# Two zero products instead of twelve ahead of TensorE's first real product

### Which function is being tuned?

```python
def _L0_xattn_ref(q, k, v, mask, ...):
    qp = relu(q @ Wq + bias_q)
    kp = relu(k @ Wk + bias_k)
    vp = relu(v @ Wv + bias_v)
    scores = relu(einsum('bqe,bke->bqk', qp, kp))
    logits = scores / sqrt(512) + mask
    return relu(einsum('bqk,bke->bqe', logits, vp))

def _L0_ffn_ref(x, w_gate, w_up, w_down):
    return einsum('bsh,dh->bsd', silu(x @ wg.T) * (x @ wu.T), wd)    # w/127 each

x = x + tanh(g_xattn) * _L0_xattn_ref(layernorm(x), ctx, ctx, mask, ...)
x = x + tanh(g_ffn) * _L0_ffn_ref(layernorm(x), ...)
```

### What was edited?

The constant WARM_UP goes from 12 to 2. The loop that it counts stands in TensorE's program, and nothing else reads it.

```diff
-    WARM_UP = 12
+    WARM_UP = 2
```

### What does the profiler show before the change?

How to read it: one execution, slowest core, us unless ns; L and a number is a source line. 1 busy time by engine, 2 the same in 40 slices (tenths; PEclk the granted TensorE clock), 3 DMA queues, 4 the chain that set the end, 5 groups by cost and what they waited for, 6 DMA issues and landing times.

```text
span 280.9 us, 2909 instructions; the slowest of 8 cores (278.9 to 280.9 us)
## 1 busy us (share of the span) xinstructions
PE 275.5 (98%) x1134; PEld 228.4 (81%) x1134; DVE 130.9 (47%) x211; ACT 95.9 (34%) x155; POOL 13.9 (5%) x21
## 2 busy tenths in 40 slices
PE   7999999999999999999999999999999999999995
PEld 6888888888888888878888888888888888888883
DVE  3554999976736161852435332331234322123234
ACT  4462513110235629591443322322121221212220
POOL 0135001107000000000000000000000000000000
PEclk9988888888888888888888888999999999999999
DMA  6999923555998000000000000000000400000004
GB/s 193 337 320 349 333 76 123 152 149 126 323 334 267 5 2 0 2 0 0 2 7 0 0 1 1 2 0 0 2 0 0 149 0 2 0 0 0 2 0 149
DMA packets 8198, 23.95 MB, mean 85 GB/s; under 512 B 736, under 2 KB 992, under 8 KB 8176
## 3 DMA queue, kind: packets, MB, share of 16 engines
q1 hardware_dynamic: 5264, 13.63, 14.7%
q0 software_dynamic: 2912, 10.03, 12.1%
HBM read 21.56 MB, written 2.10 MB: 84 GB/s over the span
## 4 chain that ended last, share of the span: by engine, by line
PE 91%; ACT 4%; DVE 2%; issue 1%; DVEq 0%; ACTq 0%
PE bank L856 32%; PE acc L869 8%; PE acc L870 8%; PE acc L706 5%; PE acc L707 5%; PE acc L708 5%; PE bank L706 4%; PE bank L707 4%; PE bank L708 4%; ACT bias_kv L397 3%; PE bank L754 3%; PE acc L793 2%; PE bank L799 2%; PE acc L803 1%; PE acc L802 1%; PE bank L803 1%
## 5 line engine op out<-in xcount | busy, mean ns | idle before, releaser
L856 PE MATMUL bank<-turned,gate_up 128*128 128x512 f32 x192 | 48.9, 412 | 0.0
L672 DVE TENSOR_TENSOR staged<-bank,staged 128x512 f32<-128x512 f32 x24 | 16.6, 692 | 68.4 <-PE bank L856 66.1
L856 PEld LDWEIGHTS bank<-turned,gate_up 128*128 128x128 f32 x192 | 38.9, 203 | 8.2 <-issue 0.3
L856 PE MATMUL bank<-shared,gate_up 128*128 128x512 f32 x192 | 45.1, 389 | 0.0
L856 PEld LDWEIGHTS bank<-shared,gate_up 128*128 128x128 f32 x192 | 36.0, 188 | 7.5
L869 PE MATMUL acc<-ffn_down,value_hidden 128*128 128x512 f32 x96 | 38.5, 401 | 0.0
L870 PE MATMUL acc<-ffn_down,value_hidden 128*128 128x512 f32 x96 | 38.1, 397 | 0.0
L462 ACT ACTIVATE value_hidden<-staged 128x512 fp32r<-128x512 f32 x24 | 15.2, 632 | 48.1 <-DVE staged L672 48.1
L457 ACT ACTIVATE staged<-bank 128x512 f32<-128x512 f32 x24 | 14.4, 598 | 44.9 <-PE bank L856 44.9
L674 DVE TENSOR_TENSOR value_hidden<-staged,value_hidden 128x512 fp32r<-128x512 f32 x24 | 16.6, 693 | 19.5 <-ACT value_hidden L462 19.5
L869 PEld LDWEIGHTS acc<-ffn_down,value_hidden 128*128 128x128 f32 x96 | 18.6, 194 | 3.7
(11 more groups left out here) (90 smaller groups left out, 392.4 us busy)
## 6 DMA issues: line engine op xcount, KB each, us to landing
mask_rows<-mask_t_dram SPq DMA_DIRECT2D x4, 1024.0 KB, 10.3
ffn_down<-wd_t_dram POOLq DMA_DIRECT2D x3, 1024.0 KB, 6.5
gate_up<-wu_t_dram POOLq DMA_DIRECT2D x4, 768.0 KB, 15.8
gate_up<-wg_t_dram POOLq DMA_DIRECT2D x4, 768.0 KB, 15.7
rows<-first_in_dram SPq DMA_DIRECT2D x4, 512.0 KB, 7.5
rows<-second_in_dram SPq DMA_DIRECT2D x4, 512.0 KB, 7.9
rows<-x_dram SPq DMA_DIRECT2D x8, 256.0 KB, 12.1
out_dram<-rows SPq DMA_DIRECT2D x7, 256.0 KB, 2.4
```

The source lines that it names most:

```text
L672: nc.vector.tensor_tensor(s, bank[place["u", b, c] % BANKS][:, :], s, ALU.mult).then_inc(hid_full, 1)
L856: last = mm(dst[:, :], left, right, start=(i == 0 and not large), stop=(i == len(terms) - 1))
```

### How fast was the old version?

| what | value |
| --- | --- |
| time, median of 3 runs | 282.66 us (282.18 to 283.03) |
| the profiled execution | 282.66 us, of which the span on the slowest core is 280.9 us |
| spans of the eight cores | 278.9 to 280.9 us |
| TensorE busy | 275.5 us, 98% of the span |
| chain that ended last | TensorE 91%, ScalarE 4%, VectorE 2% |
| granted TensorE clock, mean of the cores | 0.889 to 0.892 |

### Faster or slower?

Run time went down by 3.4%.

The changed kernel took 273.12 us (median of four runs, 272.25 to 283.78) against 282.48 us before: ratio 0.966, 95% interval 0.962 to 0.970. Forecast were 283.7 us and "slower".

What follows compares the result with a forecast made beforehand. TensorE, busy 98% of the span, bounds the kernel. Gain 1.0 us, cost 2.3, net +1.3; a small part of a possible 0.5 given back leaves +1.0: 283.7 us, 8 chances in 10 for 282.6 to 284.8.

Steps and rivals of the forecast that it cites:

- net loss of 1.3 us: TensorE's opening: 1.0 us gained by starting real work sooner, against 2.3 us lost to real products at the slow pace.
- The earlier start: TensorE's opening: real work can start at about 5.9 instead of 6.88 us, a gain of 1.0 us.
- The slow stretch of real products: Lasting until about 11.4 us, it holds 12 or 13 real products; 11 more, each 0.21 us longer, cost 2.3 us.
- 4.1 us of idle: Second way to the +1.3 us: this idle replaces twelve zero products that would fill 2.7 us at the fast pace.
- up to 4 us later: Granted clock's fall at 12 to 13 us follows TensorE's climb; with its return unmoved, gives back about 0.5 us.
- "Faster": The outcome that the whole kernel gets faster by over 0.3%; chance 0.10.
- every route considered to it: Strongest not-slower way: high level after about 4 us of real work, fall 4 us later, return unmoved; 282.9 us.

### Why was the prediction wrong?

**What set the measured outcome.** Before the change every pair of cores dropped from full granted clock to 0.81 between 11.5 and 14.1 us and stayed there for 159 to 163 us. With two zero products most pairs do not drop, and their granted clock is 1.00 through the same stretch, but for short dips behind two waits. Side by side on one chip with this habit, pairs were down in 27 of 28 cases with twelve zero products and in 4 of 20 with two. A single pair down holds the whole time near 283 us, so there only two of five runs of the changed kernel were faster, 273.3 and 273.5 us against 282.5 us; in the first comparison three of four were. On two more chips the kernel before has no drop, takes 272.2 and 272.3 us, and the same change makes it 0.64% and 0.49% slower. So the 3.4% measured first is the absence of the drop, not any work saved, and it would not have come out on every chip or in every run.

**The opening.** Forecast: a net loss of 1.3 us, because real work starts sooner but runs its first dozen products at the slow pace. The sign and size were right: on the chips without the drop the ratios of 1.0064 and 1.0049 make the loss 1.7 and 1.3 us. Its terms were not, and that they cancelled is luck. The earlier start, 1.0 us, came on the even cores only: their real products began at 5.2 us, those of the odd cores at 7.1 to 7.3 us, where they had begun at 6.7 to 7.3 us before. The slow stretch of real products was to last 5.5 us and hold 12 or 13; it lasted 2.8 to 5.1 us. On core 4, for which the sum was made, the 25th real product started at 12.77 us against 12.89 us before: no loss. On the slowest core, 3, which gained no earlier start, it started at 14.81 us against 12.82 us. The cross-check by "4.1 us of idle" does not come out of the forecast's own times either: from 2.5 to 5.9 us are 3.4 us.

**The step that failed.** The prediction took the fall of the clock as given and asked only when it comes: "up to 4 us later", worth at most 0.5 us. It never asked whether it comes at all. That it comes depends on the opening: with ten zero products put behind the wait for data, so that real products again began at or near the fast pace, 14 of 16 pairs dropped and the time was 286.4 us; with twelve early zero products and then idling until real products began at the slow pace at 14 us, 4 of 20 did. The late zeros also had the changed kernel's wait after the first two zeros, so unbroken early work is not the cause; and the second kernel had all twelve zeros, so their number is not. What remains is how the real products begin. That the fall answers the step in load when fast zeros give way to fast real data fits the order of the counts, but it is argued and cannot be the whole: the step is not needed, as 4 of 20 pairs and, with all cores held to a common start at the slow pace, 8 of 20 pairs dropped without it. On the six cores that dropped so in one trace, the fall came 4.9 to 6.0 us after the pace had doubled in the middle of real data. Nor did any run measure a current, or part the fast pace at the start from zeros running straight into real data.

The Trainium skill, page TensorE: Matmul & The Clock Gate, Part 1, tells of a peak-current limiter that holds a die at 13/16 of the clock while dense products last, and says that all-zero operands do not trip it. The level agrees (0.81). No run here tests the point on zeros: the twelve zero products ran without the drop, but on core 3 they ran at the fast pace only from about 4.7 to 6.0 us, while the falls came 3.5 us or more after the pace had doubled. Two points differ, and the measurement decides: the cores dropped by pairs and not by whole dies, and each pair was back at 1.00 after 159 to 163 us with the products as dense as before.

**Where the rest of the gain went.** Real products start 0.2625 us apart at 0.81 (eight from 13.95 to 16.05 us) and 0.226 apart at 1.00 (eight from 13.00 to 14.81 us). Over 163 us the drop costs 163 x (1 - 0.226/0.2625), about 22.6 us. Only 9.4 us of span were gained (280.9 less 271.5). The opening takes 1.9. Two waits that the slower TensorE had nearly hidden take 3.5 and 3.0, less the 0.4 it had before: 6.1. The first is the end of a branch in TensorE's own program, which took 6.7 us here and 3.4 us before, when queued products covered it; the second is for the check of the weights. Behind them TensorE runs at half clock: windows of 5 us at 0.52 and at 0.80, and of 10 us at 0.83, make about 10.2 us at that level. About 1.0 us of it lies inside the first wait; in the other 9.2 products 0.427 apart lose 9.2 x (1 - 0.226/0.427), 4.3 us. 22.6 - 1.9 - 6.1 - 4.3 is 10.3, against 9.4 measured; 22.6 takes every product for one of 128x512, and some are smaller. The start times of equal products tell the same story without an estimate: just before the first wait the changed kernel was 9.4 us ahead (87.35 against 96.79 us), behind the second 2.9 us (124.38 against 127.25 us), and from the end of the drop on 9.3 us.

**The chances.** "Faster" got 0.10 because every route considered to it kept the fall and moved it. The row that should have widened the range was in hand: granted clock 0.81 for 163 of 281 us, with its beginning five microseconds behind the very stretch that the change edits. A return to 1.00 there while TensorE stayed just as dense also said that load alone does not keep it down.

**What stays open.** Whether the two cores of a pair starting together raises the odds: with all cores held to a common cold start 8 of 20 pairs dropped, and with the changed kernel's own spread starts 4 of 20 and 1 of 16, but in other measurements. Two kernels that let some cores run eight zero products more, to set the two cores of a pair or whole pairs apart, ran where nothing drops (277.7 and 277.4 us). Why some chips have the drop and others did not, whether it is the chip or the hour, and why the branch took longer after the change, was not tried.

### What carries over to other kernels?

When a profile shows the granted clock at 0.81 for a long stretch, price its whole removal, here 22 us of products, and ask what in the microseconds before its start the change touches; a forecast needs that case as a branch of its own. Warming TensorE on zeros gained 0.5 to 0.6% where the clock stays up; where the clock dropped behind them, the kernel took 3.4% longer than the runs that started on two zeros and kept their clock. So compare openings on several chips, and look at the clock of every pair of cores before crediting a ratio to the edit.

### What did the runs show of the hardware?

- One kernel, the one before, takes 272.2 to 273.0 us in three measurements on two chips and 282.5 to 282.9 us in the three others; the mean granted clock is about 0.99 in the first and 0.89 in the second.
- Both cores of a pair drop within 0.3 us of each other and stay down equally long (159.1 us on cores 0 and 1, 163.1 us on the other pairs of the kernel before; 159.9 to 163.2 us with ten of the zero products put behind the wait for data).
- A single pair down sets the time of all eight cores: 282.8 us with one pair down, 273.5 us with none.
- A wait of 3.5 us at 88 us cost more than itself: the products behind it ran 0.43 us apart, with the granted clock at 0.52 from 90 to 95 us and at 0.80 from 95 to 100 us.
- A branch in TensorE's program (the `If` in front of attention) took 3.4 to 3.9 us on the eight cores before the change and 4.9 to 6.7 us after it. After the change the next product started 0.1 to 0.2 us behind its end on every core (91.05 and 91.22 us on core 3); before it, queued products covered nearly all of the branch.
